# Message rows of a graph network written to free rows by source block, and summed in the node update

**Trace summary.** One profiled execution on the slowest core, in us unless ns is written; L12 is line 12 of the kernel. 1 busy time (PEld: TensorE's weight loads), 2 busy tenths in 40 slices (PEclk: granted clock), 3 DMA queues, 4 the chain that ended last, 5 costly groups with the idle time before them and its releaser, 6 DMA issues. The chain is left out here.

```text
span 6094.1 us, 98210 instructions
## 1 busy us (share of the span) xinstructions
PE 4694.0 (77%) x30022; PEld 2962.1 (49%) x30022; DVE 3519.9 (58%) x11940; ACT 1318.9 (22%) x2738; POOL 4497.4 (74%) x3602
## 2 busy tenths in 40 slices
PE   3777677777777777777774878989698988788986
PEld 2555455555555555555553434444344444444443
DVE  4787778778778877888774822233422234322234
ACT  0122223333333333333332500000100001000002
POOL 2788878888888888888885457777477777577775
PEclk7999999989989998999897989999799999798997
DMA  8566667667777676777776867777577777577775
GB/s 309 101 113 113 112 118 135 125 122 137 131 135 143 132 146 129 145 136 139 138 142 159 246 227 258 253 249 267 170 255 245 264 249 247 185 258 251 260 257 176
DMA packets 754253, 1123.84 MB, mean 184 GB/s; under 512 B 110383, under 2 KB 636848, under 8 KB 729597
## 3 DMA queue, kind: packets, MB, share of 16 engines
q1 hardware_dynamic: 272628, 609.56, 30.8%
q0 software_dynamic: 321856, 316.86, 30.7%
q10 hardware_dynamic: 159306, 191.59, 9.2%
HBM read 821.75 MB, written 295.91 MB: 183 GB/s over the span
## 5 line engine op out<-in xcount | busy, mean ns | idle before, releaser
L885 POOL DMA_INDIRECT sums<-total,target x1568 | 2533.0, 1615 | 557.2 <-issue 328.1
L1315 POOL DMA_INDIRECT c_rows<-t_table,src_all x1896 | 1821.8, 961 | 735.7 <-issue 616.4
L1470 PE MATMUL c_dense<-c_a_part,c_t_part 128*128 128x512 bf16 x7938 | 1792.0, 386 | 56.7 <-DMA c_t_part<-t_table 29.6
L778 PE MATMUL ps_a<-key_at,low_at 128*128 128x448 bf16 x4346 | 931.3, 359 | 608.1 <-ACT a_out L835 410.9
L1470 PEld LDWEIGHTS c_dense<-c_a_part,c_t_part 128*128 128x128 bf16 x7938 | 778.8, 99 | 1002.1 <-issue 137.0
L778 PEld LDWEIGHTS ps_a<-key_at,low_at 128*128 128x128 bf16 x4346 | 404.2, 103 | 1081.1 <-issue 593.9
L1354 DVE TENSOR_TENSOR acc<-acc,c_dense 128x512 f32<-128x512 f32 x189 | 129.8, 687 | 1313.2 <-PE c_dense L1470 1313.2
L707 DVE TENSOR_SCALAR key_at<-iota_k,key_all 128x784 bf16<-128x784 f16 x2173 | 824.3, 435 | 0.0
L747 PE MATMUL ps_rows<-mixed_w,mixed 128*128 128x128 f32 x3136 | 654.6, 292 | 186.8 <-DVE pick L666 186.8
L835 ACT ACTIVATE a_out<-ps_a 128x448 bf16<-128x448 f32 (+1 forms) x1152 | 509.9, 494 | 970.0 <-PE ps_a L778 968.8
L704 DVE TENSOR_TENSOR low_at<-iota_b,low_all 128x384 bf16<-128x384 bf16 (+3 forms) x679 | 394.8, 581 | 452.0 <-PE ps_a L778 263.8
(11 more groups left out here) (180 smaller groups left out, 3449.5 us busy)
## 6 DMA issues: line engine op xcount, KB each, us to landing
c_a_part<-a_matrix SPq DMA_DIRECT2D x189, 1792.0 KB
a_matrix<-a_out ACTq DMA_DIRECT2D x72, 1568.0 KB, 6.5
index_b<-index SPq DMA_DIRECT2D x196, 512.0 KB
mixed<-in_attrT SPq DMA_DIRECT2D x196, 256.0 KB
c_rows<-t_table,src_all POOLq DMA_INDIRECT x1896
c_t_part<-t_table SPq DMA_DIRECT2D x21, 1344.0 KB, 14.3
part<-sums SPq DMA_DIRECT2D x100, 258.0 KB, 6.0
sums<-total,target POOLq DMA_INDIRECT x1568
```

What stands on the lines that cost most here:

```text
L778: last = nc.tensor.matmul(ps_a[g][:, :, :].rearrange("p a w -> p (a w)"), low_at[:, j % 2, q, :], key_at[:, j % 2, q, bank[0] * plan.part: ...
L885: pool.indirect_dma_start(sums[k], bass.IndirectOffsetOnAxis(ap=target[:, b, q:q + 1], axis=0), total[:, b, q, :], None, compute_op=ALU.ad ...
L1315: pool.indirect_dma_start(rows[:, m % RING, q, :], None, t_tables[layer % 2], bass.IndirectOffsetOnAxis(ap=src_all[:, at], axis=0)).then_i ...
L1470: last = nc.tensor.matmul(ps_d[U % 2][:, :].rearrange("f (k d) -> f k d", d=NODES_A), t_part[:, G % 2, h, piece * FEATURES:(piece + 1) * F ...
```

**Timings so far.**

- time, median of 3: 6096.34 us (6096.17 to 6111.35)
- the profiled execution: 6095.86 us, its span 6094.1 us
- TensorE matmul busy: 4694.0 us (77%)
- GpSimd busy: 4497.4 us (74%)
- VectorE busy: 3519.9 us (58%)
- ScalarE busy: 1318.9 us (22%)
- DMA: 1123.84 MB, mean 184 GB/s

**Reference program.**

```python
row, col = (edge_index[0], edge_index[1])            # src, dst
h = jnp.concatenate([x[col], edge_attr], axis=1)
h = jax.nn.relu(h @ W1a + b1a) @ W1b + b1b
sums = jax.ops.segment_sum(h, row, num_segments=x.shape[0])
cnt = jax.ops.segment_sum(jnp.ones((h.shape[0],), dtype=h.dtype), row, num_segments=x.shape[0])
agg = sums / jnp.maximum(cnt, 1.0)[:, None]
z = jnp.concatenate([x, agg], axis=1)
return jax.nn.relu(z @ W2a + b2a) @ W2b + b2b
...
x = _layernorm(x + message_block(x)); x = _layernorm(x + three_convolutions(x))
```

**Patch.** Edge `tiles` write their rows, with plain indirect DMAs, to rows of a DRAM table `regions` that nothing else writes. A region belongs to a block of 128 source nodes (98 blocks) and one of four counters (tile number modulo 4), and has room for 640 rows of 130 floats: the 128 features, a one, and the node's number in its block. The place of a row is the running count of its block and counter, kept in PSUM: one product with a triangular matrix ranks the edges of a tile in each block (`rank`), a second raises the counts (`move_on`), VectorE and ScalarE take the own block's entry (`choose`, `select`). The last 256 rows of each region are cleared by DMAs during the first 64 supers. The picks become bfloat16, and the projected nodes are stored once more as three bfloat16 pieces, `p_parts`, made in the setup. The node update loads the 2,560 rows of each block, makes 0/1 indicators of their nodes, and sums them with 20 float products per block. The old way, with additions, stays in the program as `scatter_messages_anyhow`, taken only when `crowded` says that a region overflowed. Shown are the new function's engine programs and the parts of the node update; `sync` loads and the setup are cut.

```diff
-ZEROS = 1536
-EARLY = 4
+COUNTERS = TABLES
+ZERO_ROWS = 16
+SLOTS_F = 4
+ROWW = FEATURES + 2
+PART_SLOTS = 4
...
+        mean = self.supers * EDGES / (COUNTERS * blocks)
+        slack = 5.5 * math.sqrt(mean)
+        self.room = math.ceil((mean + slack) / 32) * 32
+        self.sure = max(0, math.floor((mean - slack) / ZERO_ROWS) * ZERO_ROWS)
+        pieces = COUNTERS * (self.room - self.sure) // ZERO_ROWS
+        self.zero_each = math.ceil(pieces / (self.supers // 3))
...
-    sums = [dram(f"sums{k}", [TROWS, ROWW]) for k in range(TABLES)]
+    regions = dram("regions", [plan.regions * COUNTERS * plan.room + SUPERS * EDGES // COUNTERS, ROWW])
...
-            message_pass(nc, t, ins, p_table, index16, sums, a_matrix, SUPERS, plan)
+            scatter_messages(nc, t, ins, p_parts, index16, regions, a_matrix, SUPERS, plan)
+            scatter_messages_anyhow(nc, t, ins, p_table, index16, regions, SUPERS, plan)
...
+def scatter_messages(nc, t, ins, p_parts, index16, regions, a_matrix, SUPERS, plan):
...
+            def pick_out(n, b):
...
+                for h in range(2):
+                    nc.vector.tensor_scalar(pick[:, b, h, :], index_b[:, b, h * EDGES // 2:(h + 1) * EDGES // 2],
+                                            t["nodes_all"][:, 2 * n + h:2 * n + h + 1], None, ALU.is_equal).then_inc(picked, 1)
+            def mark_blocks(n, b):
...
+                nc.vector.tensor_tensor(hot[:, b, :, :], t["iota_r"][:, :, :],
+                                        t["block_all"][:, n * TILES:(n + 1) * TILES].unsqueeze(1).to_broadcast([P, REGIONS, TILES]),
+                                        ALU.is_equal).then_inc(hot_ready, 1)
+            def choose(n, b, s):
...
+                nc.vector.tensor_tensor(chosen_at[:, s, :, :], ps_turn[:, :, :], hot[:, b, :, s * COUNTERS:(s + 1) * COUNTERS],
+                                        ALU.mult).then_inc(chosen, 1)
+            def place(n, b):
...
+                nc.vector.tensor_tensor(position[:, r, :], turn[:, b, :], t["region_all"][:, n * TILES:(n + 1) * TILES], ALU.add).then_inc(position_ready, 1)
...
+                for n in range(SUPERS):
...
+                    pick_out(n, b)
+                    mark_blocks(n, b)
+                    if n > 0:
+                        place(n - 1, 1 - b)
+                    for j in batches[:middle]:
+                        spread_batch(j)
+                    choose(n, b, 0)
+                    for j in batches[middle:]:
+                        spread_batch(j)
+                    if n > 0:
+                        add_degrees(n - 1)
+                    choose(n, b, 1)
...
+            def rank(n, b, s):
...
+                nc.tensor.matmul(ps_turn[:, :, :], t["before_b"][:, :], hot[:, b, :, s * COUNTERS:(s + 1) * COUNTERS],
+                                 start=(n + s == 0), stop=False, skip_group_check=True).then_inc(ranked, 1)
+            def move_on(n, b, s):
+                pe.wait_ge(chosen, 2 * n + s + 1)
+                nc.tensor.matmul(ps_turn[:, :, :], t["from_b"][:, :], hot[:, b, :, s * COUNTERS:(s + 1) * COUNTERS],
+                                 start=False, stop=(n == SUPERS - 1 and s == 1), skip_group_check=True).then_inc(moved_on, 1)
+            def make_rows(n, b, h):
...
+                for q in range(HALF):
+                    nc.tensor.matmul(ps_rows[h][:, q, :], attr[:, b, (h * HALF + q) * P:(h * HALF + q + 1) * P], attr_w[:, :], start=True, stop=False)
+                    for piece in range(PIECES):
+                        last = nc.tensor.matmul(ps_rows[h][:, q, :], pick[:, b, h, q * P:(q + 1) * P],
+                                                window[:, b, h, piece * FEATURES:(piece + 1) * FEATURES], start=False, stop=(piece == PIECES - 1))
+                last.then_inc(visited, 1)
...
+                    rank(n, b, 0)
+                    make_rows(n, b, 0)
+                    for j in batches[:middle]:
+                        count_batch(j)
+                    move_on(n, b, 0)
+                    rank(n, b, 1)
+                    make_rows(n, b, 1)
+                    for j in batches[middle:]:
+                        count_batch(j)
+                    if n > 0:
+                        sum_degrees(n - 1)
+                    move_on(n, b, 1)
...
+            def select(n, b, s):
...
+                for j in range(COUNTERS):
+                    nc.scalar.activation(added_up[:, s * COUNTERS + j, :], chosen_at[:, s, :, j], ACT.Copy,
+                                         accum_out=turn[:, b, s * COUNTERS + j:s * COUNTERS + j + 1]).then_inc(selected, 1)
...
+                    for j, at in zero_pieces[cleared:cleared + plan.zero_each]:
+                        act.dma_start(regions[0:REGIONS * COUNTERS * plan.room, :].rearrange("(h j r) c -> j h (r c)", j=COUNTERS, r=plan.room)
+                                      [j, :, at * ROWW:(at + ZERO_ROWS) * ROWW], zeros[0:REGIONS, :]).then_inc(zeroed, 16)
+                    cleared += plan.zero_each
+                    count_edges(n, b)
+                    rectify(n, 0)
+                    name_nodes(n)
+                    select(n, b, 0)
+                    for j in batches[:middle]:
+                        take(j)
+                    rectify(n, 1)
+                    select(n, b, 1)
+                    for j in batches[middle:]:
+                        take(j)
...
+            def scatter(n, r):
+                pool.wait_ge(position_ready, n + 1)
+                pool.wait_ge(marked, n + 1)
+                for q in range(TILES):
+                    if q % HALF == 0:
+                        pool.wait_ge(rows_ready, n * 2 + q // HALF + 1)
+                    pool.indirect_dma_start(regions, bass.IndirectOffsetOnAxis(ap=position[:, r, q:q + 1], axis=0),
+                                            rows[:, r, q, :], None).then_inc(scattered[r], 16)
...
 def update_nodes(nc, t, ins, regions, dinv_row, x1_rows, t_table, NCHUNK, plan):
+    DEEPNESS = COUNTERS * plan.room // P
...
-                    for j in range(TABLES):
-                        sp.dma_start(part[:, b, j, :, :], sums[j][at, :].rearrange("(q p) n -> p q n", p=P)).then_inc(part_in[b], 16)
+                    for q in in_regions(c):
+                        B = c * QUARTERS + q
+                        if B >= PART_SLOTS:
+                            sp.wait_ge(block_done, B - PART_SLOTS + 1)
+                        sp.dma_start(part[:, B % PART_SLOTS, :, :].rearrange("p k n -> p (k n)"),
+                                     regions[B * P * DEEPNESS:(B + 1) * P * DEEPNESS, :].rearrange("(p k) n -> p (k n)", p=P)).then_inc(part_in[B % PART_SLOTS], 16)
...
+            def mark_nodes(c, q):
...
+                nc.vector.tensor_tensor(hot[:, B % 2, :, :], t["iota_w"][:, 0:P].unsqueeze(1).to_broadcast([P, DEEPNESS, P]),
+                                        part[:, B % PART_SLOTS, :, FEATURES + 1].unsqueeze(2).to_broadcast([P, DEEPNESS, P]), ALU.is_equal).then_inc(hot_ready, 1)
...
+            def sum_block(c, q):
...
+                for k in range(DEEPNESS):
+                    last = nc.tensor.matmul(ps_sum[g][:, q % 2, :], hot[:, B % 2, k, :], part[:, B % PART_SLOTS, k, 0:FEATURES + 1],
+                                            start=(k == 0), stop=(k == DEEPNESS - 1))
+                last.then_inc(block_done, 1)
```

More of the change, by code:

```diff
@@ L268, in setup @@
         dst_in, steps, reduced = sem("dst_all_in"), sem("wide_steps"), sem("wide_reduced")
-        zeroed, cleared = sem("zeroed"), sem("cleared")
+        parts_stored = [sem(f"parts_stored{b}") for b in range(DEEP)]
+        first_part, left_ready, second_part, third_part = sem("first_part"), sem("left_ready"), sem("second_part"), sem("third_part")
         made, multiplied, biased = sem("made"), sem("multiplied"), sem("biased")
@@ L281, in _ @@
                 sp.sem_inc(stored[b], 16)
-            for k in range(NCHUNK + DEEP - 1):
+            for k in range(NCHUNK + DEEP):
                 if k < NCHUNK:
@@ L497, in _ @@
                     judge()
[L498 removed]
+                if slot == 7 and len(rounds) > 1:
                     shorten(1)
@@ L574, in message_pass @@
     carrier = t["carrier"]
+    REGIONS, ROOM = plan.regions, plan.room
+    TOTAL_ROWS = REGIONS * COUNTERS * ROOM
+    clear_pieces = [(j, at) for j in range(COUNTERS) for at in range(0, ROOM, ZERO_ROWS)]
     with ExitStack() as ctx:
@@ L621, in message_pass, with idle, program @@
         block = ctx.enter_context(nc.Block())
-        def supers(eng, wide, one):
-            if not wide:
-                for n in range(SUPERS):
-                    one(n, n // 2, n % 2)
-                return
-            with eng.Fori(0, SUPERS // 2) as i:
-                for b in range(2):
-                    one(i * 2 + b, i, b)
+        def idle(eng):
+            eng.sem_inc(carrier, 1)
         @block.sync
         def _(sp):
-            def program(wide):
+            def program(crowded):
```

(166 more changed lines are left out.)

655 lines of the change are left out of this document (437 added, 218 removed).

**Forecast.** Four engines near 10 us per super, imperfectly overlapped, were taken to bound the message stage, TensorE the node update. 6096 - 650 + 430 - 10 = 5866 us, range 5640 to 6190.

**After the run.** New time over old: 1.1814, so slower.

The changed kernel takes 7205.54 us (median; 7197.29 to 7213.17), the kernel before 6096.26 us beside it: ratio 1.1814, interval 1.1799 to 1.1829, 18% slower. The profiled execution's span is 7199.2 us.

| | before | after | difference |
|---|---|---|---|
| up to the first scatter | 171.7 | 183.4 | +12 |
| message stage | 3073 | 3406 | +333 |
| node update | 295 | 1062 | +767 |
| convolutions | 2555 | 2548 | -7 |

The account below looks back on a forecast made before the run.

Parts of the forecast that it names:

- a plain scatter costs GpSimd as much as a gather: Message stage, GpSimd: without additions a scatter takes a gather's 0.96 us plus 0.39 us idle; eight make 10.8 us per super.
- The way to the other side: Message stage: plain scatter still holds GpSimd 1.62 us, only some 200 us saved, kernel near 6330 us; slower given 0.21.
- four engines near 10 us of work per super, which hand work over twice, would need 12.4 us: Message stage: imperfect overlap makes 12.4 us per super where it was 15.7, saving 196 x 3.3 = 650 us.
- The allowance: Message stage: time added for imperfect overlap of four engines near 10 us per super, giving 12.4 us.
- TensorE's own work per super is about 9.5 us, and VectorE's 10.2: Message stage: TensorE drops full-precision window and duplicate sums, adds three-piece products, 9.5 us; VectorE estimated at 10.2 us.
- the node update would grow by 430 us to about 720 us, TensorE being its limit: Node update: reading 98 regions and summing each with 20 float products, 440 us on TensorE, grows it from about 290 us.
- VectorE's indicators, 12 us per chunk: Node update: indicators add about 12 us per chunk to VectorE, which stays below TensorE.
- The size of one product: Node update, TensorE: one float product takes about 0.225 us, so 98 x 20 make 440 us.
- Setup and convolutions: Outside both stages: setup saves 10 us because tables are no longer cleared; convolutions stay.

**Why the prediction was wrong.**

The kernel was forecast at 5866 us, faster, and took 7205.54 us. Of the 1340 us between, 983 lie in the message stage (650 us less forecast, 333 more measured) and 337 in the node update (430 us more forecast, 767 measured). **The main cause is the order of independent work on VectorE in two stages.** With the same instructions issued in another order on that engine alone (in the message stage degree additions and places behind the first half of a super's indicator batches and the first counter product, in the node update each block's indicators one place earlier), the kernel took 5565.36 us, 1640 us less and 8.7% below the kernel before. In the message stage the order cost 3406 - 2143 = 1263 us, in the node update 1062 - 684 = 378 us.

- **That a plain scatter costs GpSimd as much as a gather, about 1.35 us with its idle time, eight to a super 10.8 us**: right. It measured 1.02 us on average and 0.30 us between two; in the reordered kernel (1.06 and 0.30 us) GpSimd was full at 10.9 us per super. The way to the other side that the forecast feared, a scatter that still takes 1.62 us, did not occur.
- **That four engines near 10 us of work per super, which hand work over twice, would need 12.4 us**: this is the step that failed. The allowance, 2.4 us over 10 and 1.6 over GpSimd's 10.8, was not worked out from the order of the instructions. A super took 17.4 us (3406/196), and with the order mended 10.9, so it was the order that decided, to either side of the allowance. VectorE's queue ran degree additions, which wait for TensorE's last product of the super, ahead of the counter product that TensorE needs to go on, and ahead of the next batches. So the two engines stood for each other once in every super: TensorE 2.5 us for the counters and 0.6 us for the block marks (287.0 and 73.5 us in 115 supers), and VectorE was only 49% busy. The rest of the 6.5 us above the reordered kernel's 10.9 is a lower clock: TensorE's same instructions were busy 14.2 us per super (82% of 17.4) at 0.78 granted, against 10.7 us at 0.99 when the waits were gone. Moving the degree additions alone took 558 us off the kernel; with both stages' orders mended so far (6269.26 us), moving the batches ahead of places and degrees as well gave a further 704 us.
- **That TensorE's own work per super is about 9.5 us, and VectorE's 10.2**: the first a little low, the second high. TensorE's was 10.7 us at a clock of 0.99 (98% of 10.9), VectorE's 8.5 us (49% of 17.4). Neither size decides the outcome: with 16 of TensorE's 24 products of picks left out of every super, while the batches still stood behind places and degrees, the kernel took 6257.79 us in place of 6269.26.
- **That the node update would grow by 430 us to about 720 us, TensorE being its limit**: the work was sized well, the order was not looked at. With indicators made one place earlier the stage took 684 to 686 us, TensorE 99% busy. As written it took 1062 us. Noting that VectorE's indicators, 12 us per chunk, are fewer microseconds than TensorE's products was no argument: two of a chunk's four indicators stood in VectorE's queue behind an operation that waits, through ScalarE, for a late product of TensorE. So TensorE stood two times 6 us per chunk, and the products after each wait began at 1.2 GHz (6.2 to 6.5 us a block in place of 4.63). The size of one product, put at 0.225 us, was right: 4.63 / 20 = 0.23 us.
- **Setup and convolutions**: 10 us less was forecast for the setup, 12 us more came; the convolutions stayed within 7 us.

The trace shows that work on VectorE waits in the order of issue: the counter product, whose ranks were finished at 1996.07 us, started at 2003.60, directly behind the degree additions of 2002.64 and 2003.39. The Trainium skill (DVE: scalar operands, raw-bit mode, write accounting and state across instructions, section "Flops that outlive an instruction") calls VectorE's queue one in-order queue; the trace agrees.

**What to carry to other kernels.**

Sums of busy time per engine say what a loop could take; whether it does hangs on the order in each queue. Here the same instructions took 17.4 us per super in one order and 10.9, the time of the fullest engines, in another. For every wait on another engine, ask what stands behind it in the queue, and whether the engine that is waited for needs one of those things. Put work whose inputs are ready ahead of work that must wait for another engine. When two engines are both well under full and each waits for the other, look there before you trim work: 16 of 24 products less gave 11 us, one further move of the same instructions 704 us.

**What the hardware showed.**

- Short waits cost twice. After waits of 2.34 and 0.49 us, ended by 2005.2 us, TensorE's granted clock was 0.50 from 2005.6 to 2014 us: a pair of float products took 0.79 us (1.2 GHz) and right behind that stretch 0.48 us (2.4 GHz). How long the low level lasts differs from super to super; over the stage the waits come to 3.1 us per super and the lower clock to 3.5 us more of busy time (14.2 against 10.7 us). The Trainium skill (TensorE: Matmul & The Clock Gate, section "Part 1: The HAM clock gate") says that the throttled state is the default and that activity releases it; the trace agrees, 0.78 granted with the waits and 0.99 without.
- Less work can go with a lower clock: with 16 products of a super left out, the granted clock from 1600 to 2800 us was 0.83 where it had been 0.88, TensorE waited 29 us longer there, and the kernel's time hardly moved (6257.79 and 6269.26 us).
- A plain indirect write of 128 rows of 520 bytes held GpSimd 0.96 us, a gather of 128 rows 0.95 us, and an adding write of 128 rows of 516 bytes 1.56 us (medians; the means are 1.02, 0.96 and 1.62 us).
